# Conditioning as matmuls on two halves of TensorE's rows, in place of one block-diagonal matmul

### Which function is being tuned?

```python
def _L0_cond_ref(x, weights, condition):
    W = weights[condition]                       # 128 x 64 x 64
    return jnp.einsum('bct,bcd->bdt', x, W)      # y, 128 x 64 x 1024

def _L0_ffn_ref(x, A, B, Wr):
    ...
    scores = xf @ Wr.T                           # 64 experts
    top_vals, top_idx = jax.lax.top_k(scores, TOPK)
    gates = jax.nn.softmax(top_vals, axis=-1)
    G = jnp.zeros((N, K), xf.dtype).at[jnp.arange(N)[:, None], top_idx].set(gates)
    h = jnp.einsum('nd,krd->nkr', xf, A)
    out = jnp.einsum('nkr,kdr->nd', h * G[:, :, None], B)
    return (out * SCALING).reshape(*prefix, -1)

x = x + _L0_ffn_ref(_L0_cond_ref(x, L0_cond_weights, itok_B_0_15), ...)
```

### Which lines change?

The weights of the conditions lie in a tile `w_rows` of 64 columns per row tile, the first item's matrix on partitions 0 to 63 and the second's on 64 to 127, without the zeros. `condition` works a pair of chunks at a time: each former matmul is two matmuls, one per item, on 64 partitions each with 64 moving columns, and the two items' results go to two different banks of `ob`. The semaphore `y_ps` now counts pairs, the low parts wait for both high parts of their pair, and the two split operations read their chunk from two banks through `conditioned(c)`. Routing follows one pair behind.

```diff
-        w_diag = sb("w_diag", [P, TILES, P])
+        w_rows = sb("w_rows", [P, TILES, C])
...
-            if isinstance(g, int) and g == 0:
-                eng.wait_ge(w_zeroed, 1)
-            else:
-                eng.wait_ge(y_ps, DC * g)
+            if not isinstance(g, int) or g > 0:
+                eng.wait_ge(y_ps, PAIRS * g)
             for (t, h), w in zip(blocks, which):
-                eng.dma_start(w_diag[h * C:(h + 1) * C, t, h * C:(h + 1) * C],
+                eng.dma_start(w_rows[h * C:(h + 1) * C, t, :],
...
+        def conditioned(c):
+
+            banks = ob[:, 2 * (c // 2 % 2):2 * (c // 2 % 2) + 2, (c % 2) * TILES * C:(c % 2 + 1) * TILES * C]
+            return banks.rearrange("p h (t q) -> p t h q", t=TILES)
...
             def y_hi_part(g, c):
-                act.wait_ge(y_ps, DC * g + (c + 1))
-                nc.scalar.activation(y_hi[:, c, :], ob[:, c % OSLOTS, :], ACT.Copy).then_inc(y_hid, 1)
+                act.wait_ge(y_ps, PAIRS * g + (c // 2 + 1))
+                nc.scalar.activation(y_hi[:, c, :].rearrange("p (t h q) -> p t h q", t=TILES, h=BPT), conditioned(c),
+                                     ACT.Copy).then_inc(y_hid, 1)
...
             def y_lo_part(g, c):
-                dve.wait_ge(y_hid, DC * g + (c + 1))
-                nc.vector.tensor_tensor(y_lo[:, c, :], ob[:, c % OSLOTS, :], y_hi[:, c, :].bitcast(F32),
+                dve.wait_ge(y_hid, DC * g + 2 * (c // 2 + 1))
+                by_tile = "p (t h q) -> p t h q"
+                nc.vector.tensor_tensor(y_lo[:, c, :].rearrange(by_tile, t=TILES, h=BPT), conditioned(c),
+                                        y_hi[:, c, :].rearrange(by_tile, t=TILES, h=BPT).bitcast(F32),
                                         ALU.subtract).then_inc(y_lod, 1)
...
-            nc.vector.memset(w_diag[:, :, :], 0.0).then_inc(w_zeroed, 1)
...
-            def condition(g, c):
-
-                pair = c // 2
-                if c == 0:
+            def condition(g, pair):
+
+                if pair == 0:
                     pe.wait_ge(w_landed, 16 * TILES * BPT * (g + 1))
-                if c % 2 == 0:
-                    pe.wait_ge(x_landed[pair], 16 * (g + 1))
-
-                if c >= OSLOTS:
-                    pe.wait_ge(y_lod, DC * g + (c + 1 - OSLOTS))
+                pe.wait_ge(x_landed[pair], 16 * (g + 1))
+                if pair >= 2:
+                    pe.wait_ge(y_lod, DC * g + (2 * pair - 2))
                 elif not isinstance(g, int) or g > 1:
-                    pe.wait_ge(o_done, OUTS * g - OUTS + (c + 1 - OSLOTS))
-                for t in range(TILES):
-                    last = nc.tensor.matmul(ob[:, c % OSLOTS, t * P:(t + 1) * P],
-                                            x_in[:, pair, t, (c % 2) * P:(c % 2 + 1) * P],
-                                            w_diag[:, t, :], start=True, stop=True)
+                    pe.wait_ge(o_done, OUTS * g - OUTS + (2 * pair + 2 - OSLOTS))
+                for c in (2 * pair, 2 * pair + 1):
+                    for t in range(TILES):
+                        for h in range(BPT):
+                            rs = slice(h * C, (h + 1) * C)
+                            at = (c % 2) * TILES * C + t * C
+                            last = nc.tensor.matmul(ob[:, 2 * (pair % 2) + h, at:at + C],
+                                                    x_in[rs, pair, t, (c % 2) * P:(c % 2 + 1) * P],
+                                                    w_rows[rs, t, :], start=True, stop=True)
                 last.then_inc(y_ps, 1)
...
-                LAG = 2
-                for c in range(DC):
-                    condition(g, c)
-                    if c >= LAG:
-                        route(g, c - LAG)
+                for pair in range(PAIRS):
+                    condition(g, pair)
+                    if pair >= 1:
+                        route(g, 2 * pair - 2)
+                        route(g, 2 * pair - 1)
                 between()
-                for c in range(DC - LAG, DC):
+                for c in range(DC - 2, DC):
                     route(g, c)
```

More of the change, by code:

```diff
@@ L99, in conditioned_moe_kernel @@
         consts = sem("consts")
-        w_zeroed = sem("w_zeroed")
         cond_in = sem("cond_in")
@@ L177, in load_x_pair @@
                 if not isinstance(g, int) or g > 0:
-                    sp.wait_ge(y_ps, DC * g + (2 * pair + 2 - DC))
+                    sp.wait_ge(y_ps, PAIRS * g + (pair + 1 - PAIRS))
                 sp.dma_start(x_in[:, pair, :, :],
```

### What did one profiled run look like?

The page is one execution under the profiler, slowest core; times in us unless marked ns, Lnnn a source line. Parts: engine busy times, 40 slices in busy tenths (PEclk is TensorE's granted clock), DMA queues, the critical chain, the costliest instruction groups (busy, mean ns, idle before and its releaser), DMA issues.

```text
span 1610.8 us, 21317 instructions
## 1 busy us (share of the span) xinstructions
PE 1598.2 (99%) x7656; PEld 1342.4 (83%) x7656; DVE 478.4 (30%) x1187; ACT 227.6 (14%) x467; POOL 9.1 (1%) x14
## 2 busy tenths in 40 slices
PE   7999999999999999999999999999999999999999
PEld 6888888888888888888888888888888888888887
DVE  5541231413323132231422314123141231413212
ACT  4420110201102020110201102011020110201101
POOL 1100000000000000000000000000000000000000
PEclk9999999999999999999999999999999999999999
DMA  9414233141431414224042240423413233141412
GB/s 280 115 54 97 81 100 112 53 95 64 110 102 63 109 41 120 90 71 135 31 105 81 84 127 26 105 81 96 116 45 89 78 106 105 57 102 52 116 42 79
DMA packets 125365, 145.52 MB, mean 90 GB/s; under 512 B 17697, under 2 KB 91426, under 8 KB 125346
## 3 DMA queue, kind: packets, MB, share of 16 engines
q1 hardware_dynamic: 125026, 145.20, 31.5%
q10 hardware_dynamic: 320, 0.07, 0.0%
HBM read 78.12 MB, written 33.55 MB: 69 GB/s over the span
## 4 chain that ended last, share of the span: by engine, by line
PE 98%; DVE 1%; ACTq 0%; ACT 0%; issue 0%; DMA 0%; DVEq 0%
PE ob L613 43%; PE hb L597 43%; PE ob L545 7%; PE sb_bank L555 2%; PE sb_bank L557 2%; PE ob L529 1%; PE tr_bank L577 0%; PE sb_bank L584 0%; ACTq L167 0%; DVE b_lo L373 0%; ACTq L159 0%; DVE a_lo L373 0%; ACT L276 0%; DMA cond_sb<-in_itok_B 0%; DVE rest L432 0%
## 5 line engine op out<-in xcount | busy, mean ns | idle before, releaser
L613 PE MATMUL ob<-b_hi,ps_lo 128*128 128x512 f32 x1024 | 401.8, 392 | 0.0
L597 PE MATMUL hb<-y_hi,a_lo 128*128 128x512 f32 x1024 | 399.0, 390 | 0.0
L613 PE MATMUL ob<-b_hi,ps_hi 128*128 128x512 f32 x1024 | 398.9, 390 | 0.0
L613 PE MATMUL ob<-b_lo,ps_hi 128*128 128x512 f32 x1024 | 398.7, 389 | 0.0
L597 PE MATMUL hb<-y_hi,a_hi 128*128 128x512 f32 x1024 | 398.4, 389 | 0.0
L597 PE MATMUL hb<-y_lo,a_hi 128*128 128x512 f32 x1024 | 398.4, 389 | 0.0
L299 ACT ACTIVATE ps_hi<-p_t 128x256 fp32r<-128x256 f32 x256 | 106.6, 417 | 1032.6 <-DVE p_t L384 657.9
L384 DVE TENSOR_TENSOR p_t<-hb,p_t 128x512 f32<-128x512 f32 x128 | 88.5, 691 | 534.8 <-PE hb L597 531.1
L613 PEld LDWEIGHTS ob<-b_hi,ps_hi 128*128 128x128 f32 x1024 | 192.2, 188 | 40.8
L597 PEld LDWEIGHTS hb<-y_hi,a_lo 128*128 128x128 f32 x1024 | 192.2, 188 | 40.0 <-issue 0.2
L597 PEld LDWEIGHTS hb<-y_hi,a_hi 128*128 128x128 f32 x1024 | 192.2, 188 | 40.0
(11 more groups left out here) (44 smaller groups left out, 305.8 us busy)
## 6 DMA issues: line engine op xcount, KB each, us to landing
x_in<-in_x SPq DMA_DIRECT2D x64, 512.0 KB, 5.1
p_t<-sg SPq DMA_DIRECT2D x256, 128.0 KB
io<-in_x SPq DMA_DIRECT2D x128, 256.0 KB, 3.7
out<-io SPq DMA_DIRECT2D x128, 256.0 KB, 2.1
a_stage<-in_L_ffn_A SPq DMA_DIRECT2D x8, 512.0 KB, 9.6
b_stage<-in_L_ffn_B SPq DMA_DIRECT2D x8, 512.0 KB, 8.9
w_diag<-in_L_cond_weights SPq DMA_DIRECT2D x124, 16.0 KB, 1.9
wr_stage<-in_L_ffn_Wr SPq DMA_DIRECT2D x2, 256.0 KB, 4.0
```

The source lines that it names most:

```text
L597: last = nc.tensor.matmul(hb[:, m % 2, :], w[:, c, ms], y[:, c, :], start=(c == 0 and i == 0), stop=(c == DC - 1 and i == 2))
L613: last = nc.tensor.matmul(ob[:, k % OSLOTS, :], p[:, slot, i, :], b[:, m, ds], start=(m == 0 and j == 0), stop=(m == MC - 1 and j == 2))
```

### What were the times without the change?

| | before |
|---|---|
| time, median of two runs | 1612.15 us |
| span of the profiled execution | 1610.8 us |
| TensorE matmuls busy | 1598.2 us, 99% |
| TensorE weight loads busy | 1342.4 us, 83% |
| VectorE busy | 478.4 us, 30% |
| ScalarE busy | 227.6 us, 14% |
| share of TensorE's conditioning line (L545) in the chain that ended last | 7% |

### Did it help?

New time over old: 1.0214, so slower.

The changed kernel takes 1646.74 us (median of two runs, 1646.25 to 1647.24) against 1612.15 us before: ratio 1.0214, 95% interval 1.0195 to 1.0234, 34.6 us slower. Slower is clear of the noise; whether it is slower by more than 2% the interval leaves open. The profiled execution spans 1645.4 us, and TensorE is again busy for 99% of it.

What follows compares the result with a forecast made beforehand. TensorE, busy for 99% of the span, was taken to bound the kernel. Conditioning unchanged at 7.1 us a group, +5 us for the handshake and about 2 us back from clearing and first group gave 1615 us, range 1570 to 1728 us.

Steps and rivals of the forecast that it cites:

- no change beyond 2%: Whole kernel: time within 2% of before, given chance 0.4, with 1615 us as the forecast.
- weight loads that don't overlap: Conditioning on TensorE: every load keeps 0.111 us, 14.2 us a group, +114 us, 1726 us; slower by over 2%, chance 0.35.
- conditioning stays at 7.1 us a group: Conditioning on TensorE: halves overlap, loads keep their price, two passes share a 0.111 us slot, 64 slots a group.
- the wait of the handshake: Stage up to the first down-projection: low part waits for both high parts, 10.2 against 9.9 us, +5 us in all.
- the clearing that falls away and the first group: Removed clearing of the weights and the first group: together claimed to give back about 2 us.
- Faster, 1572 us: Conditioning: moving columns set the price, halves overlap, 3.5 us a group; VectorE holds stage at 7.4 us; over 2% faster, chance 0.25.

### Why the prediction held in its main step and missed the loss

The forecast was 1615 us, most likely no change beyond 2%; measured were 1646.7 us, 34.6 us slower than before, ratio 1.021. The range reached that far only because it also allowed for weight loads that don't overlap, which is not what happened: that the time lies in it is luck.

**The main cause.** Doubling the matmuls bought no TensorE time, and what came with it cost 34.6 us in three pieces: a wait for the low parts of the conditioned values, the turns between 128-row and 64-row work, and a start at half speed. The start is 7.9 us: they come back when the first group alone is conditioned with the old block-diagonal matmuls. The wait and the turns together are 1.78 us in each of 15 groups, 26.7 us, and two runs divide them differently. The pair-wise handshake alone (one signal for two chunks, and low parts that wait for both high parts), on the old matmuls, costs 13.4 us and leaves 0.85 us a group, 12.8 us, to the turns. In the changed kernel, taking the two splits out of the wait gives back 8.7 us and leaves 1.14 us a group, 17.1 us. With the 7.9 us of the start the first division sums to 34.1 us and the second to 33.7 us.

**Right: conditioning stays at 7.1 us a group.** The forecast had two half-row passes share the 0.111 us slot of one full-row pass. The trace has passes 0.0555 us apart, 128 of them, 7.1 us. The mechanism was shown: with the same 64 moving columns on all rows a pass takes 0.111 us and the kernel 1734.1 us, so the price doesn't follow the moving columns; with a pair's passes of one half all before those of the other a pass takes about 0.09 us at full clock, and the kernel 1885.9 us. Halving the moving columns saves nothing, and overlapping the halves pays back just the doubled number. That this price is the weight load's was argued and not shown: no run changed a load's width. And as a half-row pass behind one of its own half takes about 0.09 us, the 0.111 us that two overlapping ones share is not simply the price of one of them. The Trainium skill, "TensorE: Matmul & The Clock Gate", section "LDWEIGHTS (loading the stationary operand)", has the load's time follow its columns and not its rows, some P / 1.2 ns for P columns, which for 128 columns is an estimate of 107 ns. The 0.111 us of a pass on all rows agree; the 0.09 us of a pass on 64 rows are less than that, and there the measurement decides.

**Wrong: the wait of the handshake was sized at 0.3 us a group.** With the pair-wise signals alone, on the old matmuls, it is 0.93 us, 13.9 us in the 15 groups of the loop. The forecast laid the high and low parts one behind the other and left out what the old code had between chunk 0 and chunk 1: a split of gated values on ScalarE (0.41 us) and one on VectorE (0.42 us). Once the low part of chunk 0 has to wait for the high part of chunk 1, both lie on the chain. The forecast's own terms put the second low part at 1.78 + 2 x 0.598 + 2 x 0.691 = 4.36 us, and 5.63 us of TensorE's work follow (0.23 us of routing, two pairs of 1.78 us and four chunks routed at 0.46 us), 10.0 us and not the 10.2 it names; with the 0.83 us of the two splits it is 10.8 us, and 10.84 were measured. With the two splits moved behind the pair the changed kernel took 1638.0 us, 8.7 us less, and TensorE's chain ran through without a wait.

**Missing: the turns.** The forecast had no term for going from 128-row to 64-row matmuls and back. Each round trip costs 0.36 us beyond the work, three of them in a group. With two more turns in each group the conditioning stage grew by 0.73 us, 0.36 for each one added. With the same 64-column passes on all rows, so that there is no turn, the matmul after the passes took 0.29 instead of 0.43 us and a burst of 32 passes 3.52 us, no more than its passes. The Trainium skill, "TensorEngine Tiling (Array Packing)", section "Key Properties", says that a change of tiling mode drains TensorE, and that different tiles can load and multiply in parallel. The traces agree with the first by 0.36 us a turn and with the second by 0.0555 us a pass.

**Wrong sign: the start.** The forecast gave back about 2 us for the clearing that falls away and the first group, with no row for it, and no run shows it. Instead the up projection starts 8.6 us later, as TensorE works at half speed until about 32 us (0.43 us for a 512-column matmul) and not until 15 us. It came with the 64-column passes and not with the half rows: with 64 columns on all rows routing still took 0.43 us at 33 us, and with the pair-wise handshake on the old matmuls the start was as before. The first group alone on the old block-diagonal matmuls brought the time to 1638.9 us and the up projection's second block back to 36.96 us from 45.55 (before: 36.94).

**The other outcomes that the forecast priced.** Faster, 1572 us, needed the moving columns to set the price; a pass on full rows with 64 columns took 0.111 us, as with 128, which excludes that. Slower, 1726 us, needed loads of the two halves that don't overlap. That this did not happen is the interleaving: where a pair's matmuls were sorted by half, the time went beyond 1726 us, to 1885.9 us, as the granted clock also fell to 0.50 within conditioning.

### What carries over to other kernels?

Before cutting a small matmul into row halves, ask what sets the price of a pass: here 64 moving columns cost as much as 128, so the split had to double the passes and the overlap only paid for that. Interleave the halves instruction by instruction (0.0555 against about 0.09 us a pass), keep 64-row work in few, long bursts (0.36 us a turn), and keep the first group of a program on matmuls with 128 moving columns, if its start is as exposed as here (7.9 us). And when a handshake is made coarser, look in each engine's queue at what stands between the two pieces that now wait for each other.

### What did the runs show that was not expected?

- The granted clock fell to 0.50 in conditioning when neighbouring passes stood on the same half, after full-speed up projections and with TensorE busy all the time; the interleaved order on the same work stayed at 1.00. With two more turns a group it fell in one group of the trace (0.50 from 204 to 212 us). What sets it off in one order and not in the other stays open.
- 64-column passes on full rows kept TensorE at half speed at the start for as long as those on halves did (512-column matmuls at 0.43 us until 33.9 and about 32 us), yet in the later groups they ran at 0.111 us a pass without a fall, behind the up projection.
- A pass on one half behind another on the same half takes about 0.09 us, less than the 0.111 us of a pass on all rows. No run tried why.
